# Twelve row transfers a head instead of six, and a new table of slots

### What does this kernel compute?

```python
def reference(x, ...):
    x = x + _L0_conv_ref(_gn(x), ...)
    x = x + _L1_conv_ref(_gn(x), w_qkv, b_qkv, w_proj, b_proj)
    return x
...
    # in _L1_conv_ref, per head, window and its nine neighbours
    attn = jnp.einsum('bhxyqd,bhxykd->bhxyqk', q * scale, k9)
    attn = jnp.where(vmask[None, None, :, :, None, :], attn, neg)
    attn = jax.nn.softmax(attn, axis=-1)
    out = jnp.einsum('bhxyqk,bhxykd->bhxyqd', attn, v9)
```

### Which lines change?

Before, a head's rows come by six transfers: for Q and for K one of 48 rows (three products), one of 32 and one of 16, with K's part repeated by a broadcast source. After, each of the six products has its own transfer of 16 rows for Q and one for K, twelve a head and 48 a phase; the rows and bytes are the same, in another order within a block. PLAN, MAX_AT and OUT_AT have new entries. OUT_AT, whose 20 entries for each phase all get new positions within their steps of four slots, is left out below.

```diff
@@ -52,9 +52,10 @@
 SCALE = D ** -0.5
 
 
-ROW_BLOCKS = [(0, 3, 0), (48, 2, 1), (80, 1, 2)]
+
+PRODUCTS = [(0, 0), (1, 0), (2, 0), (0, 1), (1, 1), (0, 2)]
 ROWS_QK = D * 6
-LOADS_HEAD = 2 * len(ROW_BLOCKS)
+LOADS_HEAD = 2 * len(PRODUCTS)
 ROWS_MAX = ROWS_QK
 ROWS_MASK = ROWS_QK + 2
 ROWS_ALL = ROWS_MASK + NW
@@ -158,60 +159,60 @@
 
 PLAN = {
     0: {
-        "NP": [1.7, 3.3, 11, 11.2, 12.6, 12.7],
-        "P2": [21.7, 24.7],
-        "XN0": [9.2, 9.2, 9.5],
-        "PN": [10.4],
-        "F": [9.5, 12.1, 13.5, 16.5, 20, 23],
-        "A": [15.7, 18.8],
-        "DYN": [21.7],
-        "COPY": [26.4],
-        "N0": [26.4, 26.9, 30.8, 46.3, 51.4, 55.4],
-        "Y": [25.4, 26.1],
-        "O": [27, 29.6, 31.1, 32.5, 34.5, 36.2, 37.8, 38.4],
-        "ST1": [32.6, 33.5, 35.8, 37.9, 38.5, 39.6],
-        "N1": [59.3, 61.9, 70.8, 72.4, 76.6, 79.8],
-        "GM1": [43.9],
-        "GV1": [45.9],
-        "XN1": [50, 52.1, 55.4],
-        "QK0": [56.1, 59.4, 63.1, 65.8, 68.2, 73.9],
-        "PLACE": [66],
-        "MT": [71.7],
+        "NP": [1.4, 2.1, 4.1, 6.5, 9.5, 10.6],
+        "P2": [12.2, 24.6],
+        "XN0": [9.4, 9.5, 10.9],
+        "PN": [10],
+        "F": [14.3, 15.9, 22.2, 23.2, 27, 29.6],
+        "A": [11, 18.4],
+        "DYN": [19.7],
+        "COPY": [28.2],
+        "N0": [29.6, 31.4, 32.6, 47.2, 50.7, 50.8],
+        "Y": [30.6, 32.3],
+        "O": [38.9, 41.5, 44.7, 46.9, 47, 48.1, 49.9, 51.8],
+        "ST1": [45.9, 46.8, 48.4, 50.6, 52.5, 55.5],
+        "N1": [60.7, 62.5, 68.2, 68.6, 73.6, 75.1],
+        "GM1": [57.5],
+        "GV1": [59.8],
+        "XN1": [60.2, 63.9, 71.5],
+        "QK0": [63.7, 64.3, 67.2, 69.8, 74.5, 76.8],
+        "PLACE": [67.9],
+        "MT": [72.2],
     },
     1: {
-        "NP": [2.4, 5.7, 7.2, 12.4, 25.7, 25.7],
-        "V": [0.3, 2.8, 4.8, 8, 27.9],
-        "N0": [27.8, 28.1, 30.3, 31.4, 42.5, 45.8],
-        "QK1": [33, 35, 39.6, 43.1, 59.7, 66.7],
-        "QM": [37.7, 41.8, 53.6, 57.2, 69.3, 70.3],
-        "P0": [49.2, 55],
-        "N1": [57.5, 57.6, 64.4, 64.7, 68.7, 68.9],
-        "ST0": [39.1, 67.3, 69.9, 70.8, 71.6, 75.3],
-        "PLACE": [64.4],
-        "P1": [70.1, 72.6],
-        "PM": [77.9, 78.5, 79.5],
-        "MT": [68.9],
-        "GM0": [76.3],
-        "GV0": [79.3],
+        "NP": [1.3, 7.2, 9.8, 10.2, 10.6, 13.2],
+        "V": [1.3, 4.9, 8.4, 13, 19.8],
+        "N0": [27.1, 27.3, 34.6, 39, 41.5, 44.7],
+        "QK1": [47.3, 49.3, 51.1, 59.7, 61.3, 68.5],
+        "QM": [49.7, 51, 59.6, 64.3, 71.1, 74.7],
+        "P0": [53.3, 57],
+        "N1": [60, 60.8, 62.9, 63.7, 66.7, 69],
+        "ST0": [57, 63.1, 68.5, 69.5, 72.7, 74.3],
+        "PLACE": [67.9],
+        "P1": [72.9, 75.8],
+        "PM": [77.5, 79.1, 79.9],
+        "MT": [70.9],
+        "GM0": [77.3],
+        "GV0": [79.7],
     },
 }
 MAX_AT = {
     0: [
-        0, 0, 0, 0, 0, 0, 0, 0, 0, 0, 0, 0, 0, 3, 2, 2, 1, 2, 2, 0,
-        2, 3, 0, 3, 2, 3, 3, 3, 1, 2, 0, 3, 2, 1, 1, 0, 2, 2, 2, 0,
-        0, 2, 0, 0, 3, 0, 0, 0, 1, 1, 2, 0, 0, 0, 0, 0, 0, 0, 0, 1,
-        0, 1, 2, 0, 0, 3, 1, 0, 0, 0, 0, 0, 0, 0, 0, 0, 0, 0, 0, 0,
+        0, 0, 0, 0, 0, 0, 0, 0, 0, 0, 0, 0, 0, 0, 0, 3, 0, 2, 1, 1,
+        2, 0, 2, 3, 3, 0, 3, 0, 3, 0, 3, 3, 3, 2, 2, 0, 3, 1, 2, 2,
+        1, 2, 1, 1, 1, 2, 1, 2, 1, 1, 1, 0, 0, 1, 0, 0, 0, 0, 1, 0,
+        0, 1, 1, 0, 0, 0, 2, 0, 0, 0, 0, 0, 0, 0, 0, 0, 0, 0, 0, 0,
     ],
     1: [
-        0, 0, 0, 0, 0, 0, 0, 0, 0, 3, 1, 1, 2, 1, 1, 2, 1, 0, 2, 1,
-        1, 1, 1, 1, 0, 1, 1, 0, 0, 3, 2, 0, 2, 1, 2, 3, 2, 2, 2, 0,
-        1, 2, 0, 1, 2, 1, 0, 3, 0, 0, 0, 2, 1, 0, 1, 0, 2, 1, 1, 0,
-        1, 2, 1, 0, 2, 0, 0, 0, 0, 0, 0, 0, 0, 0, 0, 0, 0, 0, 0, 0,
+        0, 0, 0, 0, 0, 0, 0, 0, 0, 0, 0, 0, 0, 0, 2, 2, 0, 2, 0, 2,
+        0, 2, 0, 2, 2, 1, 1, 2, 1, 0, 0, 1, 3, 0, 1, 2, 4, 0, 3, 0,
+        3, 0, 1, 1, 0, 0, 3, 1, 3, 1, 2, 1, 2, 2, 0, 2, 0, 0, 0, 1,
+        3, 0, 1, 1, 2, 0, 0, 1, 0, 0, 0, 0, 0, 0, 0, 0, 0, 0, 0, 0,
     ],
 }
...
@@ -512,12 +513,10 @@
                     sp.wait_ge(s_sc, n_read)
                 for j in range(HG):
                     q_from, k_from = slice(D * j, D * j + D), slice(64 + D * j, 64 + D * j + D)
-                    for row, n, k_part in ROW_BLOCKS:
-                        rows = slice(row, row + n * D)
-                        q_src = split[q_from, 0:n, :]
-                        k_src = split[k_from, k_part, :].unsqueeze(1).to_broadcast([D, n, HW])
-                        sp.dma_start(q_rows[rows, g * HG + j, :], q_src).then_inc(s_rows[j], 16)
-                        sp.dma_start(k_rows[rows, g * HG + j, :], k_src).then_inc(s_rows[j], 16)
+                    for r, (q_part, k_part) in enumerate(PRODUCTS):
+                        rows = slice(D * r, D * r + D)
+                        sp.dma_start(q_rows[rows, g * HG + j, :], split[q_from, q_part, :]).then_inc(s_rows[j], 16)
+                        sp.dma_start(k_rows[rows, g * HG + j, :], split[k_from, k_part, :]).then_inc(s_rows[j], 16)
 
             def load_max(u, g):
```

More of the change, by code:

```diff
@@ L212 @@
 OUT_AT = {
-    0: [(2, 3), (2,), (2, 3), (1, 2), (1, 2), (0,), (0, 3), (0, 2), (3,), (0, 3), (2, 3), (0, 2), (1, 2, 3), (1, 2), (3,), (0, 2), (1, 2, 3), (2, 3), (0, 2, 3), (2,)],
-    1: [(1, 2), (1,), (1, 3), (0, 3), (0, 1), (1, 2), (1,), (0, 2), (0, 1, 2), (1,), (0, 2), (1, 3), (0, 2), (1,), (0, 3), (2, 3), (1, 2, 3), (2, 3), (1, 2, 3), (1, 2)],
+    0: [(2, 3), (1, 3), (0, 2), (1, 3), (1, 2), (0, 1), (3,), (1, 2), (0, 3), (0, 3), (1, 2, 3), (0, 2), (1, 2, 3), (0, 2), (3,), (3,), (2, 3), (2, 3), (0,), (0, 2)],
+    1: [(0, 2), (0, 3), (0, 2), (0, 1), (1, 2), (1,), (2, 3), (0, 3), (1, 2), (3,), (0, 1), (2,), (0,), (2, 3), (3,), (1, 2), (0, 1), (1, 3), (1, 2, 3), (3,)],
 }
```

### Where does the old version spend its time?

How to read it: one execution, slowest core, us unless ns; L and a number is a source line. 1 busy time by engine, 2 the same in 40 slices (tenths; PEclk the granted TensorE clock), 3 DMA queues, 4 the chain that set the end, 5 groups by cost and what they waited for, 6 DMA issues and landing times.

```text
span 4560.5 us, 252953 instructions
## 1 busy us (share of the span) xinstructions
PE 4139.1 (91%) x115608; PEld 2749.8 (60%) x115608; DVE 3709.4 (81%) x7431; ACT 3222.4 (71%) x6689; POOL 1159.6 (25%) x1484
## 2 busy tenths in 40 slices
PE   4899999999999989999999899999999999999998
PEld 1466666666666656666666666666666666666664
DVE  3788888888888878888888789888889888888874
ACT  1477677777777767677777677777777777776776
POOL 1222222222223222223222222222222222222220
PEclk9799999999999999999999999999999999999999
DMA  2244343343343343432443433443433443433431
GB/s 47 57 95 83 68 91 62 78 94 77 74 91 60 81 94 66 82 76 64 94 91 65 86 68 72 94 79 71 91 64 76 94 84 67 91 64 75 94 62 36
DMA packets 161308, 348.50 MB, mean 76 GB/s; under 512 B 44801, under 2 KB 94593, under 8 KB 156145
## 3 DMA queue, kind: packets, MB, share of 16 engines
q1 hardware_dynamic: 160240, 332.32, 36.3%
HBM read 38.85 MB, written 37.75 MB: 17 GB/s over the span
## 4 chain that ended last, share of the span: by engine, by line
PE 64%; DVE 18%; ACT 7%; issue 6%; DMA 3%; SPq 2%; POOL 0%; ACTq 0%; POOLq 0%; DVEq 0%
PE misc L699 17%; PE mxp L699 17%; PE score L699 16%; PE acc_a L699 9%; DVE block_pair L1129 6%; PE acc_b L699 5%; ACT probs L969 4%; DVE block_side L1129 4%; DMA q_rows<-side_hl 2%; DVE rest L1096 2%; ACT split L935 1%; DMA k_rows<-split 1%; DVE split L1099 1%; ACT v_tok L951 1%; DVE turned L1167 1%
## 5 line engine op out<-in xcount | busy, mean ns | idle before, releaser
L969 ACT ACTIVATE probs<-score 128x512 f32<-128x512 f32 (+2 forms) x5120 | 2568.7, 533 | 796.4 <-PE score L699 722.5
L1129 DVE TENSOR_REDUCE block_pair<-mxp 128x4 f32<-128x512 f32 x3072 | 1912.2, 677 | 315.3 <-PE mxp L699 307.3
L699 PE MATMUL score<-q_rows,k_rows 104*32 104x256 bf16 (+2 forms) x36864 | 1919.1, 271 | 170.9 <-ACT probs L969 82.3
L699 PE MATMUL mxp<-k_rows,q_rows 96*32 96x256 bf16 (+2 forms) x38912 | 1483.5, 260 | 101.1 <-issue 87.2
L699 PEld LDWEIGHTS score<-q_rows,k_rows 104*32 104x32 bf16 x36864 | 964.5, 96 | 938.4 <-ACT probs L969 467.2
L699 PEld LDWEIGHTS mxp<-k_rows,q_rows 96*32 96x32 bf16 x38912 | 939.9, 97 | 296.0 <-issue 127.1
L699 PE MATMUL acc_a<-probs,v_tok 128*17 128x256 f32 (+4 forms) x15360 | 978.7, 336 | 21.9 <-issue 18.0
L1129 DVE TENSOR_REDUCE block_side<-mxp 128x8 f32<-128x512 f32 x1024 | 650.2, 679 | 90.4 <-PE mxp L699 86.9
L699 PEld LDWEIGHTS acc_a<-probs,v_tok 128*17 128x17 f32 x15360 | 423.4, 98 | 187.1 <-issue 83.6
L642 POOL TENSOR_TENSOR split<-rest,split 128x384 bf16<-128x384 f32 x384 | 355.7, 929 | 704.6 <-DVE split L1099 442.2
L699 PE MATMUL acc_b<-probs,v_tok 128*17 128x256 f32 (+2 forms) x8704 | 506.9, 299 | 6.4 <-issue 6.3
(11 more groups left out here) (82 smaller groups left out, 2784.8 us busy)
## 6 DMA issues: line engine op xcount, KB each, us to landing
q_rows<-split SPq DMA_DIRECT2D x256, 216.0 KB, 4.2
k_rows<-split SPq DMA_DIRECT2D x256, 216.0 KB, 4.8
x_in<-in_x SPq DMA_DIRECT2D x32, 1152.0 KB, 7.3
q_rows<-split SPq DMA_DIRECT2D x256, 144.0 KB, 4.8
k_rows<-split SPq DMA_DIRECT2D x256, 144.0 KB, 4.1
out<-x_old SPq DMA_DIRECT2D x96, 384.0 KB, 2.7
v_tok<-v_tok SPq DMA_DIRECT2D x256, 102.0 KB, 3.9
q_rows<-split SPq DMA_DIRECT2D x256, 72.0 KB, 3.2
```

The costliest lines, as they stand in the source:

```text
L699: last = nc.tensor.matmul(o[part, :], lhsT[:, part], rhs, start=start, stop=stop, skip_group_check=True)
L969: nc.scalar.activation(probs[s % 2][:, j, 0:w], score[n % 2][:, 0:w], ACT.Exp).then_inc(s_ex, 1)
L1129: nc.vector.tensor_reduce(dst, src, AX.X, ALU.max).then_inc(s_mr, 1)
```

### How fast was the old version?

| what | before |
|---|---|
| time, median of 3 runs | 4560.03 us (4547.85 to 4560.59) |
| profiled execution, its own time | 4562.34 us |
| profiled execution, span | 4560.5 us |
| PE busy (matmul) | 4139.1 us, 91% |
| PE weight loads | 2749.8 us, 60% |
| DVE busy | 3709.4 us, 81% |
| ACT busy | 3222.4 us, 71% |
| POOL busy | 1159.6 us, 25% |
| transfers by queue q1, share of 16 DMA engines | 36.3% |
| chain that ended last: PE, DVE, ACT, DMA | 64%, 18%, 7%, 3% |

### What was predicted before the run?

The prediction took PE to bound the loop, with DVE close behind. A net +0.5 us a pair, times 31, gave about 15 us more and 4575 us in all, range 4480 to 4670 us.

### What happened to the run time?

Run time went up by 2.1%.

The changed kernel took 4652.43 us, median of 4 runs (4646.91 to 4655.09), the kernel before 4557.52 us (4547.85 to 4560.59): a ratio of 1.0214, with a 95% interval of 1.0196 to 1.0232. That is 95 us more.

What follows compares the result with a forecast made beforehand.

Steps and rivals of the forecast that it cites:

- What bounds the kernel: In the loop, PE is busy 126.28 of 133 us a pair and bounds it; DVE, 116.05 us, is close behind.
- Longer loading, mostly off the path: At phase start, 48 issues take 31 us, the first head lands after 10.9 instead of 9.2 us; first maximum steps follow it.
- No gain from the transfers themselves: In the row loads, the bytes stay the same, so the transfers themselves bring no gain.
- The table costs a half us a pair: Before the first maxima, DVE loses 7 slots, 5.8 us a pair, partly filled by old phase-end pieces; net +0.5 us a pair.
- The way to the other side: In the loop, the new order wins 2 of PE's 6.7 us idle a pair: about 4498 us; chance of faster 0.38.

### Why was the prediction right or wrong?

The kernel's loop is some 30 pairs of phases. At the start of a phase SP's queue copies the Q and K rows of the next four heads from the buffer `split`, head by head, and TensorE's products for the row maxima of a head wait for its rows; VectorE takes the maxima. The change issues these copies as twelve small transfers a head instead of six, and lays the pieces of work out anew (the new table).

The prediction forecast a small loss, 15 us, 4575 us in all. Measured was a loss of 95 us, 4652.4 us against 4557.5 us, inside its range of 4480 to 4670 us. The direction was right. That the time fell inside the range is partly luck: it came out of two steps that missed by more, in opposite senses.

The main cause of the loss is the new table. With the old transfers it makes the kernel 196 us slower by itself (4748.0 against 4552.3 us), and with the best form of the transfers that was tried it still loses 1.2% (4603.6 us). Of the 95 us, 49 us went when the first head alone was put back to six transfers, and some 50 us stayed.

**What bounds the kernel.** The prediction said that TensorE bounds the loop with VectorE close behind. That fits both traces as far as busy time goes. It overlooked that part of TensorE's idle time before was a cost of the transfers themselves, and it took 133 us for a pair of phases from one window, where the mean is 137.9 us.

**Longer loading, mostly off the path.** The prediction put 48 issues at 31 us, the first head's landing at 10.9 us after the first issue, and the first maximum step of the new table behind that landing. The issues took some 36 us, since about one in seven takes 0.9 to 2.1 us instead of 0.59 us. The landing was forecast well: with the same transfers in the old table it came after 10.8 to 11.1 us on average in the two kinds of phase. But the step is not behind it. With the new table and six transfers, where nothing holds it, TensorE is at its first maximum product 10.7 to 10.8 us after the first issue. With twelve it waited for the first head's rows in 32 of 64 phases (24 us) and for the second's in 29 (17 us). With the first head alone put back to six transfers, which brings both heads forward, the kernel took 4603.6 us, 49 us less. It was right that the new table leaves room for most of the longer loading: the same transfers in the old table took 5006 us, with ScalarE waiting 238 us for the row loads to release `split`.

**No gain from the transfers themselves.** The prediction expected none, as the bytes stay the same. This step was wrong. In the new table twelve transfers are 96 us faster than six (4652 against 4748 us), in spite of the late first head. With six, the 16 DMA engines are 81% busy while the rows of a phase are loaded, and TensorE stands idle again and again about 1.4 us after the end of a packet of the instruction queue, in waits to which the profile gives no cause; with twelve the share is 61% and this idle time ends during the loading. Over the loop it was 165 us before and 49 us after, and in the new table with six transfers 149 us. These waits "for nothing that the profile shows" of up to 4.7 us stood in the trace of before and could have been read there.

**The table costs a half us a pair.** This is the term that was mis-sized most. The prediction counted only the room that VectorE loses before its first maximum, put the net at +0.5 us a pair of phases, and measured were +2.9 us a pair for the whole change and +6.3 us for the new table with the old transfers. The transfers then give 96 us of the table's 196 us back. This sharing holds in the new table alone: in the old one the same transfers cost 454 us (5006 us). The late first maxima do not explain it: with the first of them two slots earlier (a slot is one of a phase's 80 steps) in one of the two phases the kernel stayed where it was (4608.8 against 4603.6 us). The traces show TensorE waiting longer in several places: ahead of the Q and K projections for the bank `misc` (137 us against 46 us over the run), ahead of the maximum products for VectorE (148 against 63 us) and ahead of the scores for ScalarE (548 against 467 us). Which entries of the table do it was not tested and stays open; taking half of the table alone gave 4905 and 5117 us, worse than the whole.

**The way to the other side.** The prediction's rival, 4498 us, was that the new order closes some of TensorE's idle time. Some was closed, by the transfers and not by the order, and in the new table the order's cost was twice the gain.

### What carries over to other kernels?

Judge a change of transfers together with the order of work that was laid out for it, and run each part alone before sharing out a loss: here the parts cost 4.3% and 9.9% alone and 2.1% together. Look for idle time of TensorE that no semaphore explains. Where it comes at the same count of instructions modulo 256 while copies keep the DMA engines full, the copies probably delay the program's own fetch; here smaller copies, issued less densely, ended it. Put the dense form, few large transfers, where someone waits for the data, as for the first head here, and the thin form, many small ones, where nobody does.

### What did the runs show of the hardware?

TensorE's program came in 908 packets of 16.4 KB. If these packets are its program, as their number says (255 matmuls and weight loads to a packet), waits for it cost 122 us of the loop while row copies kept the DMA engines 81% busy (kernel before; 109 us with the new table and the same copies, 81% there too), and 0.3 us where the copies kept them 61% busy. The 49 us that were left came just behind the load of an image, with the engines 80 to 99% busy in the 8 us ahead of each wait.

Twelve issues of 72 KB a head move the same bytes as six of 72 to 216 KB, but most issues take 0.59 us, and with twelve SP's queue sets the pace: 36 us for 48 issues against 24.6 us for 24.
